# Moving the Hadamard butterflies of the down weights from the FFN to QKV and attention, on GpSimd

## The edit

The scales and quarter 2 of the down weights are loaded ahead of the staging of Q; quarter 3 is loaded when quarter 2's butterflies have ended, quarters 0 and 1 when the V products are copied, all ahead of the load of `w_out` in the one DMA queue of SyncE. All four quarters' butterflies run on GpSimd, quarter 2 as soon as Q is staged, the others from the end of the V products on; VectorE has none. The rotations move to blocks 0 to 7, two in each. Buffers are laid out anew for this; one row of ones is copied by a DMA instead of being set by GpSimd; a `scalar_tensor_tensor` on one column becomes a `tensor_scalar`.

```diff
 def rot_tile(r):
-    return 4 + 11 * r // NROT
+    return r // 2
-DVE_QUARTERS = (1, 2, 3)
-N_BUTTERFLY = BUTTERFLY * len(DVE_QUARTERS)
-def butterfly_end(f):
-    return min(N_BUTTERFLY, N_BUTTERFLY * (f + 1) // 10)
+QUARTERS = (2, 3, 0, 1)
...
-        x1 = at("x1", XR, [TT, D])
+        x1 = at("x1", STACKS + 6144, [TT, D])
-        wd_raw = [at(f"wd_raw{i}", VR + i * 2048, [FT, P]) for i in range(4)]
-        wd = [at("wd_hi", VR, [4, FT, P], F32R), at("wd_lo", STACKS, [4, FT, P], F32R)]
+        wd_at = (XR + 8192, XR + 10240, VR + 4224, VR + 6272)
+        wd_raw = [at(f"wd_raw{i}", wd_at[i], [FT, P]) for i in range(4)]
+        spare = at("spare", XR + 12288, [FT, P])
+        wd = [at("wd_hi", VR + 128, [4, FT, P], F32R), at("wd_lo", XR, [4, FT, P], F32R)]
...
             def _(sp):
...
                 sp.dma_start(raw[1], io["xt"][1]).then_inc(xr_ld, 16)
+                sp.dma_start(ws_dp[:, :], io["ws_dp"].partition_broadcast(P)).then_inc(ws_ld, 16)
...
+                sp.dma_start(wd_raw[2], io["wd"][2]).then_inc(wd_ld[2], 16)
                 for m in range(KT):
                     sp.wait_ge(pj_done, JOBS.index(("q", m, 0)) + 1)
...
                 load_max(PAIRS - 1)
+                sp.wait_ge(bf_done, BUTTERFLY)
+                sp.dma_start(wd_raw[3], io["wd"][3]).then_inc(wd_ld[3], 16)
+                sp.wait_ge(v_done, NB)
+                for i in range(2):
+                    sp.dma_start(wd_raw[i], io["wd"][i]).then_inc(wd_ld[i], 16)
                 sp.wait_ge(consts_done, 1)
                 sp.dma_start(wo_raw, io["wout"]).then_inc(wo_ld, 16)
...
-                sp.wait_ge(pv_done, NT)
-                sp.dma_start(ws_dp, io["ws_dp"].partition_broadcast(P)).then_inc(ws_ld, 16)
-                sp.dma_start(wd_raw[0], io["wd"][0]).then_inc(wd_ld[0], 16)
-                load_wug(2)
-                for i in range(1, 4):
-                    sp.dma_start(wd_raw[i], io["wd"][i]).then_inc(wd_ld[i], 16)
-                for f in range(3, FT):
+                for f in range(2, FT):
                     load_wug(f)
...
             def _(pool):
...
+                def butterfly(n):
+                    i = QUARTERS[n]
+                    tmp = wd_raw[3] if i == 2 else spare
+                    pool.wait_ge(wd_ld[i], 16)
+                    nc.gpsimd.tensor_tensor(wd_raw[i], wd_raw[i], column_scale(i), ALU.mult).then_inc(bf_done, 1)
+                    for stage in range(4):
+                        pool.wait_ge(bf_done, BUTTERFLY * n + 1 + 2 * stage)
+                        src, dst = near_far(i, tmp, stage)
+                        for col, op in enumerate((ALU.add, ALU.subtract)):
+                            nc.gpsimd.tensor_tensor(dst[:, :, col], src[:, :, 0], src[:, :, 1], op).then_inc(bf_done, 1)
...
                 pool.wait_ge(ones_done, 2)
-                staged_wait(pool, k_staged)
-                nc.gpsimd.memset(words(ks[1][3 * DH:3 * DH + 1, :, :]), 1.0).then_inc(ones_done, 1)
-                pool.wait_ge(ones_done, 3)
+                pool.wait_ge(ws_ld, 16)
+                butterfly(0)
+                pool.wait_ge(v_done, NB)
+                for n in range(1, 4):
+                    butterfly(n)
...
                 low_wug(0)
                 low_wug(1)
-                butterfly(0)
-                butterfly(1)
+                for r in rots_at(0):
+                    low_rot(r)
                 for f in range(FT):
                     if f + WUG_AHEAD < FT:
                         low_wug(f + WUG_AHEAD)
-                    if f < 2:
-                        butterfly(2 + f)
                     for r in rots_at(f + 1):
-                        pool.wait_ge(rot_hi, r + 1)
-                        nc.gpsimd.tensor_tensor(four(rot_part[1][r % 2]), rot_in(r),
-                                                four(words(rot_part[0][r % 2])), ALU.subtract).then_inc(rot_split, 1)
+                        low_rot(r)
...
             def _(act):
...
                 load_table(ACT.Silu)
+                def high_rot(r):
+                    act.wait_ge(bf_done, BUTTERFLY * len(QUARTERS))
+                    if r >= 2:
+                        act.wait_ge(rot_full, r - 1)
+                    nc.scalar.copy(four(rot_part[0][r % 2]), rot_in(r)).then_inc(rot_hi, 1)
+                for r in rots_at(0):
+                    high_rot(r)
...
             def _(dve):
...
                 for f in range(FT):
-                    for n in range(butterfly_end(f - 1) if f else 0, butterfly_end(f)):
-                        butterfly(n)
                     dve.wait_ge(up_full, f + 1)
...
             def _(pe):
...
                         if r == 0 and h == 4:
-                            pe.wait_ge(ones_done, 3)
+                            pe.wait_ge(ones_ld, 16)
```

More of the change, by code:

```diff
@@ L175, in build @@
         q_dram, k_dram = io["q_parts"], io["k_parts"]
-        warm = sb("warm", [P, BANK], BF16)
         eye_f = sb("eye", [P, P], F32)
@@ L188, in build @@
         ws = sb("ws_ug", [P, 2 * FT], F32)
+        ws_dp = sb("ws_dp", [P, D], F32)
         eps = sb("eps", [P, 1], F32)
@@ L223, in build @@
         raw = [at(f"raw{s}", XR + 16384 + s * 2048, [KT, D]) for s in range(3)]
+        warm = at("warm", WR + 1024, [BANK], BF16)
         const_raw = at("const_raw", WR, [P + G + 2 * P])
@@ L240, in build @@
         x_res = [at("x_own_res_hi", XR + 26624, [TT, D], F32R), at("x_own_res_lo", STACKS + 4096, [TT, D], F32R)]
-        x1 = at("x1", XR, [TT, D])
-        spare = [at(f"spare{s}", XR + 2048 + s * 2048, [FT, P]) for s in range(2)]
-        sil = [at(f"silu{s}", XR + 6144 + s * QN, [QN]) for s in range(2)]
-        rot_part = [[at(f"rot_part{part}_{s}", XR + 7168 + part * 1024 + s * BANK, [BANK], F32R) for s in range(2)]
+        x1 = at("x1", STACKS + 6144, [TT, D])
+        sil = [at(f"silu{s}", STACKS + s * QN, [QN]) for s in range(2)]
+        rot_part = [[at(f"rot_part{part}_{s}", XR + 12288 + part * 1024 + s * BANK, [BANK], F32R) for s in range(2)]
                     for part in range(2)]
-        ws_dp = at("ws_dp", XR + 11264, [D])
-        h_part = [[at(f"h_part{part}_{s}", XR + 12288 + part * 2048 + s * QN, [QN], F32R) for s in range(4)]
+        h_part = [[at(f"h_part{part}_{s}", XR + 8192 + part * 2048 + s * QN, [QN], F32R) for s in range(4)]
                   for part in range(2)]
@@ L252, in build @@
         wug_raw = [at(f"wug_raw{s}", WR + s * 1024, [2, KT, P]) for s in range(2)]
-        wug_at = (STACKS + 8192, STACKS + 10240, XR + 9216)
+        wug_at = (STACKS + 8192, STACKS + 10240, XR + 14336)
         wug = [[at(f"wug{s}_part{part}", wug_at[s] + part * 1024, [2, KT, P], F32R) for part in range(2)]
                for s in range(3)]
-        wd_raw = [at(f"wd_raw{i}", VR + i * 2048, [FT, P]) for i in range(4)]
-        wd = [at("wd_hi", VR, [4, FT, P], F32R), at("wd_lo", STACKS, [4, FT, P], F32R)]
+        wd_at = (XR + 8192, XR + 10240, VR + 4224, VR + 6272)
+        wd_raw = [at(f"wd_raw{i}", wd_at[i], [FT, P]) for i in range(4)]
+        spare = at("spare", XR + 12288, [FT, P])
+        wd = [at("wd_hi", VR + 128, [4, FT, P], F32R), at("wd_lo", XR, [4, FT, P], F32R)]
         warm_done = sem("warm_done")
@@ L272, in build @@
         consts_done, ones_done = sem("consts_done"), sem("ones_done")
+        ones_ld = sem("ones_row_ld")
         scales_done = sem("scales_done")
@@ L296, in build @@
         wd_ld = [sem(f"wd_ld{i}") for i in range(4)]
-        bf_pool, bf_dve = sem("butterfly_pool"), sem("butterfly_dve")
+        bf_done = sem("butterfly_done")
         rot_hi, rot_split, rot_full = sem("rot_hi"), sem("rot_split"), sem("rot_full")
@@ L339, in column_scale @@
             return ws_dp[:, i * P:(i + 1) * P].unsqueeze(1).to_broadcast([P, FT, P])
[L341 to L347, removed]
         def rot_in(r):
@@ L427, in _ @@
                 staged_wait(sp, q_staged + k_staged)
+                sp.wait_ge(ones_done, 1)
+                sp.dma_start(words(ks[1][3 * DH:3 * DH + 1, :, :]),
+                             words(ks[0][3 * DH:3 * DH + 1, :, :])).then_inc(ones_ld, 16)
                 load_max(0)
@@ L510, in low_wug, with low_rot @@
                                             ALU.subtract).then_inc(wug_done, 1)
[L512 to L521, removed]
+                def low_rot(r):
+                    pool.wait_ge(rot_hi, r + 1)
+                    nc.gpsimd.tensor_tensor(four(rot_part[1][r % 2]), rot_in(r),
+                                            four(words(rot_part[0][r % 2])), ALU.subtract).then_inc(rot_split, 1)
                 low_wug(0)
                 low_wug(1)
-                butterfly(0)
-                butterfly(1)
+                for r in rots_at(0):
+                    low_rot(r)
                 for f in range(FT):
@@ L808, in inverse_std @@
                     if t < TT - 1:
-                        nc.vector.scalar_tensor_tensor(shift[:, t:t + 1], mv[:, t, 0:1], -1.0, rstd[:, t:t + 1],
```

(3 more changed lines are left out.)

## The program it belongs to

```
x = layernorm(x + attention(x) @ w_out)                     # x: 4 x 1024 x 512, f32
y = fwht(x * SU_ug) / SCALE
h = silu(y @ W_gate.T * (Wscale_gate * SCALE)) * (y @ W_up.T * (Wscale_up * SCALE))
y = fwht(h * SU_dp) / SCALE                                 # over 2048
x = layernorm(x + y @ W_down.T * (Wscale_dp * SCALE))
```

## Where the time went without the edit

| | us |
|---|---|
| time, median of 3 | 375.07 (372.23 to 381.38) |
| profiled execution, its own time | 371.47 |
| its span on the slowest core (core 7) | 369.7 |
| PE busy | 334.3 |
| VectorE (DVE) busy | 217.2 |
| ScalarE (ACT) busy | 140.8 |
| GpSimd (POOL) busy | 127.5 |
| POOL busy from 60 to 180 us | 8.4 |
| one scaling of a quarter on POOL (L517) | 4.5 |
| one silu on ACT (L654) / one high part of a block's weights (L588) | 0.69 / 1.04 |

### One profiled run, no edit

How to read it: one execution, slowest core, us unless ns; L and a number is a source line. 1 busy time by engine, 2 the same in 40 slices (tenths; PEclk the granted TensorE clock), 3 DMA queues, 4 the chain that set the end, 5 groups by cost and what they waited for, 6 DMA issues and landing times.

```text
span 369.7 us, 4319 instructions; the slowest of 8 cores (359.4 to 369.7 us)
## 1 busy us (share of the span) xinstructions
PE 334.3 (90%) x1593; PEld 243.9 (66%) x1593; DVE 217.2 (59%) x369; ACT 140.8 (38%) x209; POOL 127.5 (34%) x60
## 2 busy tenths in 40 slices
PE   4999999789998999999849997797985999999994
PEld 1888878565554555556537785575874888888883
DVE  1717247555665666614293699999999434322255
ACT  2434311132553555587234332144342554422210
POOL 4632500300000000002277199999597484000000
PEclk9999999957999999999886999699898999999999
DMA  6686697770463540304593011311131110000002
GB/s 146 195 263 227 200 249 263 165 205 6 127 143 76 117 111 2 130 17 143 136 328 136 0 58 58 115 57 57 59 110 60 57 59 0 0 2 0 2 23 92
DMA packets 14862, 38.73 MB, mean 105 GB/s; under 512 B 3636, under 2 KB 3960, under 8 KB 13816
## 3 DMA queue, kind: packets, MB, share of 16 engines
q1 hardware_dynamic: 14840, 38.44, 35.6%
HBM read 29.95 MB, written 7.34 MB: 101 GB/s over the span
## 4 chain that ended last, share of the span: by engine, by line
PE 62%; DVE 20%; DMA 7%; issue 7%; ACT 2%; SPq 1%; DVEq 0%
PE psum L1093 11%; PE psum L1102 10%; PE psum L1000 8%; PE psum L928 7%; PE psum L895 7%; PE psum L982 6%; DVE wd_raw L845 5%; DVE spare L845 4%; PE psum L957 4%; DMA k_stacks<-k_parts 3%; PE psum L1060 3%; DMA raw<-in_wqkv 2%; DVE wd_raw L839 2%; DVE hidden L858 2%; DVE shift L809 1%
## 5 line engine op out<-in xcount | busy, mean ns | idle before, releaser
L1093 PE MATMUL psum<-xt,wug_part 128*128 128x512 f32 x384 | 95.0, 406 | 5.2 <-POOL wug_part L508 5.0
L1093 PEld LDWEIGHTS psum<-xt,wug_part 128*128 128x128 f32 x384 | 75.7, 198 | 23.0 <-POOL wug_part L508 5.9
L508 POOL TENSOR_TENSOR wug_part<-wug_raw,wug_part 128x1024 fp32r<-128x1024 f32 x16 | 44.7, 2799 | 129.1 <-ACT wug_part L588 129.1
L595 ACT ACTIVATE probs<-psum 128x1024 f32<-128x1024 f32 (+1 forms) x40 | 37.5, 938 | 47.2 <-PE psum L986 47.0
L742 DVE CUSTOM_DVE_ANT_0 masked_rows<-psum,row_mask 128x256 f32<-128x256 f32 (+1 forms) x64 | 34.4, 556 | 27.8 <-PE psum L928 27.3
L928 PE MATMUL psum<-k_stacks,q_stacks 96*128 96x512 f32 (+1 forms) x96 | 38.4, 441 | 5.0 <-issue 2.9
L1102 PE MATMUL psum<-wd_hi,h_part 128*128 128x512 f32 x128 | 39.6, 389 | 0.0
L1000 PE MATMUL psum<-probs,v_all 128*33 128x512 f32 (+7 forms) x256 | 39.3, 420 | 0.0
L534 POOL TENSOR_TENSOR rot_part<-wd_raw,rot_part 128x512 fp32r<-128x512 f32 x16 | 32.2, 2021 | 2.2 <-ACT rot_part L662 2.2
L845 DVE TENSOR_TENSOR wd_raw<-spare 128x1024 f32<-128x1024 f32 x12 | 32.2, 2709 | 0.1
L928 PEld LDWEIGHTS psum<-k_stacks,q_stacks 96*128 96x128 f32 x96 | 18.1, 203 | 18.6 <-DVE neg_max L742 6.3
(11 more groups left out here) (105 smaller groups left out, 432.5 us busy)
## 6 DMA issues: line engine op xcount, KB each, us to landing
wug_raw<-in_wug SPq DMA_DIRECT2D x16, 512.0 KB, 3.3
k_stacks<-k_parts SPq DMA_DIRECT2D x24, 256.0 KB, 4.6
k_parts<-stage_k SPq DMA_DIRECT2D x4, 1024.0 KB, 11.7
wd_raw<-in_wd SPq DMA_DIRECT2D x4, 1024.0 KB, 14.2
q_stacks<-q_parts SPq DMA_DIRECT2D x24, 128.0 KB, 3.8
raw<-in_wqkv SPq DMA_DIRECT2D x8, 256.0 KB, 7.7
q_parts<-stage_q SPq DMA_DIRECT2D x4, 512.0 KB, 4.0
raw<-in_xt SPq DMA_DIRECT2D x4, 256.0 KB, 6.8
```

Source lines behind the costliest of these rows:

```text
L508: nc.gpsimd.tensor_tensor(wug[f % 3][1], wug_raw[f % 2], words(wug[f % 3][0]), ALU.subtract).then_inc(wug_done, 1)
L595: nc.scalar.activation(probs[g % NP][:, 0:n], bank(2 * (g % 2), n), ACT.Exp, scale=SCALE).then_inc(exp_done, 1)
L1093: mm = nc.tensor.matmul(bank(banks[f % 2]), wug[f % 3][wp][:, which, k, :], xt[xp][:, k, :], start=x == 0, stop=x == 11)
```

## A guess before measuring

The prediction saw the FFN bound by VectorE's butterflies until about 283 us, then by TensorE. It gained 13.9 us there, lost at most 1 us, perhaps regained 1 us, and took 14.5 us from 375.07: 360.5 us, range 355 to 367.

## On the chip

The kernel now needs 6.0% less time.

The kernel after takes 351.48 us (median of 4 runs, 349.2 to 355.89). Against the kernel before the ratio is 0.9404, 95% interval 0.9335 to 0.9473; it is taken over undisturbed runs, so it is not the quotient of the two medians. The profiled span of the slowest core fell from 369.7 to 349.0 us.

The account below looks back on a forecast made before the run.

Parts of the forecast that it names:

- The FFN after: FFN with the butterflies gone: 16 blocks at TensorE's 5.46 us plus 7.4 us for 16 rotations, 94.8 us.
- GpSimd would keep up in the first eight blocks: First eight FFN blocks, 6.4 us each: GpSimd's low parts need 5 to 5.5 us, fitting with little to spare.
- The FFN before: FFN of the kernel before: from 206.3 to about 315.0 us, 108.7 us, so the change gains 13.9 us.
- Attention: Three more megabytes loaded ahead of attention's row maxima, with DMA engines nearly idle some 8 us: at most 1 us lost.
- VectorE's row maxima: Attention, strongest counter-case: GpSimd's SBUF traffic slows the maxima or loads delay them, TensorE loses 14 us; about 374 us.
- The out projection: Ahead of the out projection the DMA queue is emptier, which may give back 1 us.
- The sum itself: Whole kernel: 14.5 us taken from a median of 375.07 us, giving 360.5 us.
- three quarters at the 27.5 us a quarter: GpSimd's last three quarters of butterflies: some 75 us from about 85 us on, done well before 206 us.

## Looking back

### Why the prediction had the direction and the mechanism and put the gain too small

The prediction was 360.5 us, range 355 to 367; measured were 351.48 us, a ratio of 0.9404. Of the 375.07 us that the prediction started from, that ratio makes 352.7 us (350.1 to 355.3 by its interval): below the range, or at its edge. The main cause of the gain is one that it named: with VectorE's 27 butterfly operations in the FFN, VectorE and GpSimd stayed behind TensorE. With only those 27 operations left out of the kernel before, the FFN fell from 114.4 to 94.7 us and the time to 356.01 us, 0.9512 of before. What it did not name for the FFN is that the two engines held each other up while both worked on SBUF operands.

- **The FFN after: right.** It was put at 94.8 us, from blocks and rotations that TensorE ran undisturbed; it measured 94.7 us. That GpSimd would keep up in the first eight blocks was right too: 2.42 us for a block's weights and 2 x 1.31 us for the low parts of two rotations' inputs, of 6.4 us. The check by undisturbed durations was the proper one, since the disturber leaves with the change.
- **The FFN before: mis-sized by 5.8 us.** The prediction took its end as 315.0 us, one block behind the last row of the chain of work that it had read, 11 products from 309.53 us on. But that view ended at 312 us: the row was the piece that the window cut, and a whole block came behind it. The first down product starts at 320.8 us, so the FFN before took 114.5 us, not 108.7, and the gain from the FFN was 19.9 us on the slowest cores, not 13.9. A check was at hand: the waits (12.7 us) and the clock (0.83, 0.97, 0.94 and 0.91 in four stretches of 20 us, 7.0 us of full speed) add to 19.7 us.
- **The one-column shift of the normalization: not priced at all.** This is the other miss of that size. The change writes it as `tensor_scalar` in place of `scalar_tensor_tensor`, and the prediction passed over it. Before, it took up to 4.00 us for 128x1 elements and ended with GpSimd's scaling. With that one line changed in the kernel before, the normalization fell from 9.2 to 4.0 us, the transform behind it from 9.1 to 7.7 us, and the time to 366.81 us, 0.9844 of before. The trace before had it in sight, on the slowest core: TensorE waited 5.3 us at the transposes, the second longest in its list of waits.
- **The transform's 1.4 us** are the clock: before the change TensorE idled at the transposes (4.0 us at the longest), and behind it the granted clock was 0.50 from 193 to 200 us on the slowest core, up to 0.80 us for a product against 0.39; with the idle time gone the granted clock there is 1.00 and the longest product 0.50 us.
- **Attention: at most 1 us of loss was forecast, 5.0 us measured** (124.4 to 129.4 us in the median of the cores). The prediction looked at VectorE's row maxima, which read PSUM, and those kept their 0.56 and 0.69 us beside GpSimd. It overlooked an operation there with both operands in SBUF, the low part of the attention output: 0.67 us before, up to 4.68 us after, where it met a scaling of 4.53 us on GpSimd, and TensorE waited 2.6 us behind it. TensorE's waits for the loads of `k_stacks` grew as well, from at most 0.6 us a core to as much as 5.9 us. Over the 32 cores of the kernel after and of three variants that differ from it only in the FFN, attention took 125.8 us in the mean where neither is long, 131.7 us where a low part took over 3.3 us, and 129.0 us where those load waits sum to over 2 us. With three quarters' butterflies left out the stretch took 127.1 us in the median, but 126.9 us also in one variant that had them all, so that run does not price them. How the 5.0 us divide is open.
- **The out projection gave nothing back** (14.9 to 14.8 us), where 1 us was hoped for.
- **The early rotations are worth nothing**: with only them put back into blocks 4 to 14 of the kernel after, the FFN stayed at 94.7 us and the time was 348.58 us.
- **The sum itself**: 13.9 us from the FFN, 1 us lost and 1 us given back make 13.9 us; the 14.5 us that were taken off have no term for the last 0.6 us. And three quarters at the 27.5 us a quarter that it had worked out make 82.5 us, not some 75; they took 71 us, from 81.8 to 153 us, with no effect on the FFN, which starts at 205 us.

The sum, in medians of the cores: 19.7 + 5.2 + 1.4 + 0.1 - 5.0 = 21.4 us, against 369.7 - 349.0 = 20.7 us between the slowest cores' spans.

What the two engines do to each other is shown by one pair of runs: thirty additions of 128x1024 on VectorE, put into the kernel after, took 2.05 us each in the median and made the FFN 10.1 us longer when both operands lay in SBUF; with one operand in PSUM they took 1.22 us and the FFN stayed at 94.6 us. GpSimd's low parts of the rotations' inputs were 2.25 us in the first run and 1.30 us in the second. The 10.1 us are about half of the 19.7 us that the FFN lost before; the other half went with VectorE's butterflies too, and how it comes about was not tried.

The Trainium skill, "SBUF — State Buffer", section "Who interferes with whom", states this as a rule: a VectorE instruction with two SBUF inputs contends with a GpSimd instruction that reads SBUF, and one with at most one SBUF input, outside the 2-port perf modes, does not; it calls the ports that the two engines share an exclusive lock. The traces agree: 4.00 us for a one-column operation that ended with the 4.50 us scaling, 0.21 us for the form with one SBUF tensor input, and 1.22 us for additions with an operand in PSUM.

The Trainium skill, "GPSIMD Engine Reference", section "Engine selection", puts two-input elementwise work on GpSimd at about twice VectorE's time. The traces agree: for 128x1024 f32 GpSimd took 2.37 us (median, kernel after) against 1.21 us (VectorE's shortest). The move pays all the same, as GpSimd had the time to spare and TensorE did not wait for it.

### What to carry to other kernels

Before work is put on GpSimd or taken from VectorE, list VectorE's operations in that stretch with two SBUF tensor inputs, small ones too, and look at the spread between minimum and median of their durations: here a minimum of 1.21 us beside a median of 2.3 us was an engine being held up, and a 128x1 operation of 4 us was the same. Give such an operation on the critical path a form with one SBUF input (a scalar operand, or a source in PSUM), or move the work of the other engine to a stretch that has none. And take a stage's end from the first instruction of the next stage, never from the last row of a cut window.

### What the runs showed of the hardware that was not expected

A one-column VectorE operation can cost nearly as much as a whole GpSimd operation: 0.16 us at its shortest, and at its longest 3.3 to 4.0 us on each of the eight cores, beside GpSimd's scaling of 128x2048 (4.5 us). And the two engines slow each other, not one the other: beside VectorE's additions GpSimd's subtractions for the rotations rose from 1.30 to 2.25 us, while VectorE's additions took 2.05 us in the median against 1.22 us with one operand in PSUM.
